# Second attention of a decoder layer: order of its last softmax steps, and form of the routing LayerNorm

### Which function is being tuned?

```python
# second block: 16 heads of 16 features, 120 keys
attn = einsum('bhqd,bhkd->bhqk', qh * scale, kh)
m = max(attn, axis=-1, keepdims=True); e = exp(attn - m)
attn = e / (exp(-m) * 0 + 1.0 + sum(e, axis=-1, keepdims=True))
x = x + (attn @ vh) @ Wp.T + bp
# third block
y = layernorm(x)                                  # (x - mean) / sqrt(var + 1e-5)
xn = y / maximum(norm(y), 1e-12) * 16 * gamma
logits = einsum('bnd,esd->bnes', xn, sn)          # dispatch: softmax over n; combine: softmax over (e, s)
# ... slots, two matmuls with an exact gelu between them, combined, added to x
```

### What was edited?

GpSimd makes the one of step g + 1 ahead of multiplying step g; before, it did so behind it. VectorE inverts steps 20, 22 and 23 earlier in its order, and takes over the copies of steps 19 and 22 from ScalarE. Of the last step ScalarE multiplies three heads (before two), GpSimd one. TensorE transposes steps 22 and 23 ahead of the contexts of the second tile, whose projection is no longer parted, and runs fewer products of zeros: none ahead of the transposes of steps 21 to 23, 4 (before 8) ahead of step 20, and 11 (before 15) behind the transposes of the first routed tile. The routing LayerNorm computes (x - mean) * gamma without the powers (`centred`), and multiplies by the two factors of a row afterwards. GpSimd's second `scales` stands ahead of the first `split_xn3`.

```diff
--- before.py
+++ after.py
@@ -42,7 +42,8 @@
 EPS = 1e-5
 SCALE = HD ** -0.5
 RING = 2
-ACT_COPIES = (1, 2, 3, 11, 13, 15, 19, 22, 23)
+ACT_COPIES = (1, 2, 3, 11, 13, 15, 23)
+LAST_BY_ACT = 3
 OUT_PLACES = 3
 ROWS = 4
 DMA = 16
@@ -383,7 +384,7 @@
                 pool.wait_ge(rsum_ready, g + 1)
                 groups, size = (2, S) if g < PAIRS else (GH, SK)
 
-                own = slice(GH // 2 if g == STEPS - 1 else 0, groups)
+                own = slice(LAST_BY_ACT if g == STEPS - 1 else 0, groups)
                 rows = prob[:, g % ROWS, :groups * size].rearrange("p (s j) -> p s j", s=groups)[:, own]
                 nc.gpsimd.tensor_tensor(rows, rows, along(rsum[:, g % ROWS, own], "p (s a) -> p s a", (P, own.stop - own.start, size), a=1),
                                         ALU.mult).then_inc(norm_ready, 1)
@@ -467,25 +468,25 @@
             add_bias(xbp, 1, 0)
             one_and_zero(16)
             inverse_std(1, 1)
+            one_and_zero(17)
             normalise(16)
-            one_and_zero(17)
             add_bias(xbp, 1, 1)
+            one_and_zero(18)
             normalise(17)
-            one_and_zero(18)
+            one_and_zero(19)
             normalise(18)
-            one_and_zero(19)
+            one_and_zero(20)
             normalise(19)
-            one_and_zero(20)
+            one_and_zero(21)
             normalise(20)
-            one_and_zero(21)
+            one_and_zero(22)
             normalise(21)
-            one_and_zero(22)
+            one_and_zero(23)
             normalise(22)
-            one_and_zero(23)
             normalise(23)
             scales(0)
+            scales(1)
             split_xn3(0)
-            scales(1)
             split_xn3(1)
 
 
@@ -630,7 +631,7 @@
 
                 act.wait_ge(rsum_ready, STEPS)
                 r = (STEPS - 1) % ROWS
-                for s in range(GH // 2):
+                for s in range(LAST_BY_ACT):
                     rows = prob[:, r, s * SK:(s + 1) * SK]
                     m = nc.scalar.activation(rows, rows, ACT.Copy, scale=rsum[:, r, s:s + 1])
                 m.then_inc(norm_ready_act, 1)
@@ -692,12 +693,10 @@
             exponentials(20)
             exponentials(21)
             exponentials(22)
-            copy_prob(19)
             exponentials(23)
             normalise_last()
-            copy_prob(22)
+            copy_prob(23)
             copy_last_ctx(0)
-            copy_prob(23)
             copy_last_ctx(1)
             for t in range(T):
                 split_xt3(t)
@@ -886,16 +885,19 @@
                 nc.vector.tensor_tensor(X[:, t, :], bank[5][:, t * D:(t + 1) * D], X[:, t, :], ALU.add).then_inc(x_ready, 1)
                 dve.drain()
 
+            def centred(t):
+
+                nc.vector.scalar_tensor_tensor(xl[:, t, :], X[:, t, :], mean_var[:, 2, t, 0:1], gamma, ALU.subtract, ALU.mult).then_inc(xl_ready, 1)
+
             def routed(t):
 
                 dve.wait_ge(root_ready, t + 1)
                 nc.vector.tensor_scalar(clamped[:, t:t + 1], powers[:, t, 1:2], powers[:, t, 0:1], 1e-12, ALU.mult, ALU.max).then_inc(clamped_ready, 1)
-                nc.vector.tensor_scalar(xl[:, t, :], X[:, t, :], mean_var[:, 2, t, 0:1], powers[:, t, 0:1], ALU.subtract, ALU.mult).then_inc(xl_ready, 1)
                 dve.wait_ge(clamped_ready, t + 1)
                 nc.vector.reciprocal(inv[:, t:t + 1], clamped[:, t:t + 1]).then_inc(inv_ready, 1)
                 dve.wait_ge(xl_ready, t + 1)
                 dve.wait_ge(inv_ready, t + 1)
-                nc.vector.scalar_tensor_tensor(xn3[:, t, :], xl[:, t, :], inv[:, t:t + 1], gamma, ALU.mult, ALU.mult).then_inc(xn3_ready, 1)
+                nc.vector.tensor_scalar(xn3[:, t, :], xl[:, t, :], powers[:, t, 0:1], inv[:, t:t + 1], ALU.mult, ALU.mult).then_inc(xn3_ready, 1)
 
             def copy_ctx(layer, t):
 
@@ -1015,20 +1017,24 @@
             inverse(19)
             maximum(21)
             maximum(22)
+            inverse(20)
             copy_prob(18)
-            inverse(20)
             maximum(23)
             inverse(21)
+            copy_prob(19)
             copy_prob(20)
             inverse(22)
-            copy_prob(21)
             copy_ctx(1, 0)
             inverse(23)
+            copy_prob(21)
+            copy_prob(22)
             residual(1, 0)
             statistics(2, 0)
+            centred(0)
             routed(0)
             residual(1, 1)
             statistics(2, 1)
+            centred(1)
             split_xt3(0)
             routed(1)
             split_xt3(1)
@@ -1467,18 +1473,17 @@
             scores(23)
             transpose_prob(18, 4)
             transpose_prob(19)
-            transpose_prob(20, 8)
-            transpose_prob(21, 8)
+            transpose_prob(20, 4)
             contexts(1, 0, 1)
-            transpose_prob(22, 4)
+            transpose_prob(21)
             projection(1, 0)
+            transpose_prob(22)
+            transpose_prob(23)
             contexts(1, 1, 0)
-            transpose_prob(23, 4)
-            projection(1, 1, (0,))
             contexts(1, 1, 1)
-            projection(1, 1, (1,))
+            projection(1, 1)
             routed_t(0)
-            keep_warm(15, bank[7])
+            keep_warm(11, bank[7])
             routed_t(1)
             keep_warm(3, bank[1])
```

### Where does the old version spend its time?

The page is one execution under the profiler, slowest core; times in us unless marked ns, Lnnn a source line. Parts: engine busy times, 40 slices in busy tenths (PEclk is TensorE's granted clock), DMA queues, the critical chain, the costliest instruction groups (busy, mean ns, idle before and its releaser), DMA issues.

```text
span 171.5 us, 4085 instructions; the slowest of 8 cores (167.0 to 171.5 us)
## 1 busy us (share of the span) xinstructions
PE 160.1 (93%) x1588; PEld 139.2 (81%) x1588; DVE 99.4 (58%) x226; ACT 110.0 (64%) x340; POOL 85.1 (50%) x76
## 2 busy tenths in 40 slices
PE   7699899999998898979999999998999999999993
PEld 7579567778677746568589889998999999999992
DVE  4398975467389677663364785766552433524353
ACT  2278568997558567492321995599978577786700
POOL 4289047976546116554131000992287394673900
PEclk9999999999999997895799999999999999999999
DMA  5899999700000079999910000000398994000001
GB/s 79 244 294 294 322 275 316 242 21 0 4 0 4 6 220 244 292 283 310 309 62 4 0 0 0 4 0 0 101 359 242 313 321 140 0 4 0 0 0 61
DMA packets 13842, 23.02 MB, mean 134 GB/s; under 512 B 768, under 2 KB 10880, under 8 KB 13696
## 3 DMA queue, kind: packets, MB, share of 16 engines
q1 hardware_dynamic: 13824, 22.77, 44.3%
HBM read 22.51 MB, written 0.26 MB: 133 GB/s over the span
## 4 chain that ended last, share of the span: by engine, by line
PE 63%; ACT 15%; DVE 12%; issue 3%; DMA 2%; POOL 2%; DVEq 1%; SPq 0%
PE banks L1559 12%; PE banks L112 8%; PE banks L113 8%; PE banks L114 8%; PE banks L1232 6%; PE banks L1292 4%; PE banks L1321 3%; ACT col_prob L714 2%; ACT prob L565 2%; PE banks L1295 2%; DMA x_res<-in_x 2%; PE banks L1137 2%; DVE neg_max L862 2%; PE banks L1374 2%; ACT log L720 2%
## 5 line engine op out<-in xcount | busy, mean ns | idle before, releaser
L388 POOL TENSOR_TENSOR prob<-prob,rsum 128x512 f32<-128x512 f32 (+2 forms) x24 | 24.0, 1008 | 22.7 <-DVE rsum L869 14.7
L565 ACT ACTIVATE prob<-banks,neg_max 128x256 f32<-128x256 f32 (+1 forms) x64 | 26.3, 436 | 6.4 <-DVE neg_max L862 5.9
L499 POOL TENSOR_TENSOR w_split_lo<-early_w,w_split_hi 128x2048 fp32r<-128x2048 f32 x4 | 19.1, 4788 | 19.1 <-DVE w_split_hi L1074 13.9
L1080 DVE TENSOR_TENSOR hid_lo<-banks,hid_hi 128x512 fp32r<-128x512 f32 x16 | 11.1, 692 | 24.7 <-ACT hid_hi L774 24.7
L499 POOL TENSOR_TENSOR w_split_lo<-late_w,w_split_hi 128x2048 fp32r<-128x2048 f32 x4 | 18.3, 4582 | 13.2 <-ACT w_split_hi L779 13.2
L769 ACT ACTIVATE banks<-banks,lasting 128x128 f32<-128x128 f32 x64 | 18.0, 348 | 3.0 <-PE banks L1559 2.7
L112 PE MATMUL banks<-w_split_hi,hid_hi 128*128 128x256 f32 x64 | 18.7, 292 | 0.5 <-DVE hid_lo L1080 0.5
L114 PE MATMUL banks<-w_split_lo,hid_hi 128*128 128x256 f32 x64 | 18.1, 283 | 0.0
L113 PE MATMUL banks<-w_split_hi,hid_lo 128*128 128x256 f32 x64 | 18.1, 283 | 0.0
L862 DVE TENSOR_REDUCE neg_max<-banks 128x2 f32<-128x512 f32 (+1 forms) x24 | 15.6, 672 | 3.9 <-PE banks L1232 2.5
L1559 PE MATMUL banks<-inp,early_w 128*128 128x128 f32 x128 | 14.9, 275 | 0.0
(11 more groups left out here) (172 smaller groups left out, 406.9 us busy)
## 6 DMA issues: line engine op xcount, KB each, us to landing
early_w<-in_w SPq DMA_DIRECT2D x8, 1024.0 KB, 12.6
late_w<-in_w SPq DMA_DIRECT2D x8, 1024.0 KB, 15.5
slot_emb<-in_slot_embeds SPq DMA_DIRECT2D x1, 1024.0 KB, 14.7
b<-in_b SPq DMA_DIRECT2D x1, 1024.0 KB, 6.9
cross_kv<-in_cross_kv SPq DMA_DIRECT2D x1, 641.0 KB, 9.9
cross_q<-in_cross_q SPq DMA_DIRECT2D x1, 641.0 KB, 11.8
queries<-in_queries SPq DMA_DIRECT2D x1, 384.0 KB, 5.1
values<-in_values SPq DMA_DIRECT2D x1, 384.0 KB, 7.3
```

What stands on the lines that cost most here:

```text
L388: nc.gpsimd.tensor_tensor(rows, rows, along(rsum[:, g % ROWS, own], "p (s a) -> p s a", (P, own.stop - own.start, size), a=1), ALU.mult).t ...
L499: nc.gpsimd.tensor_tensor(part.lo[:], w2_of(e), part[:].hi_value(), ALU.subtract).then_inc(w2_lo, 1)
L565: m = nc.scalar.activation(prob[:, r, s * size:(s + 1) * size], score_bank(g)[:, s * size:(s + 1) * size], ACT.Exp, bias=neg_max[:, r, s:s ...
L1080: nc.vector.tensor_tensor(part.lo, hidden_bank(e, n), part.hi_value(), ALU.subtract).then_inc(h_lo, 1)
```

### What were the times without the change?

| | |
|---|---|
| time, median of 3 runs | 172.65 us (172.16 to 186.4) |
| the profiled execution: its own time, and span of its slowest core | 173.32 us, 171.5 us (core 7) |
| spans of the 8 cores in it | 167.0 to 171.5 us |
| busy of that span | TensorE 93%, its weight loads 81%, ScalarE 64%, VectorE 58%, GpSimd 50% |
| chain of work that ended last | PE 63%, ACT 15%, DVE 12%, issue 3%, DMA 2%, POOL 2% |
| granted TensorE clock, mean of each core | 1.000 on cores 0, 1, 2, 4; 0.998 on 6; 0.988 on 5; 0.980 on 3; 0.970 on 7 |

### What did the forecast say?

Small waits from engine to engine, no engine full, were taken to bind the stretch from the second attention's scores to the routing logits. Projection 2.7 us earlier, residual 0.2 later, LayerNorm 0.3 gained: 172.65 - 2.8 is about 169.8 us, range 167.3 to 172.6.

### Did it help?

New time over old: 0.971, so faster.

| | before | changed |
|---|---|---|
| time, median | 172.41 us (four: 171.92, 172.16, 172.65, 186.4) | 168.19 us (four: 167.32 to 168.58) |
| ratio | | 0.971, 95% interval 0.967 to 0.975 |
| slowest core of the profiled execution | 171.5 us | 166.2 us |
| median of its eight cores | 168.0 us | 165.2 us |

An execution counts as slow when one die ends over 1% behind the other at a lower clock, or when its time is over 1.5% above the fastest; that of 186.4 us and the profiled one of the kernel before (173.32 us) are such, and ratios and compared times are of the others.

The account below looks back on a forecast made before the run.

Parts of the forecast that it names:

- The exponentials set the pace: Second attention's last steps: with the ones ahead, the round trip leaves the path and the exponentials bind instead.
- the last step's exponentials: On ScalarE, which loses a copy: they start and end about 0.5 us earlier, near 75.6 us.
- the projection: Last projection of the second attention: near 79.5 us instead of 82.26, 2.7 us earlier.
- The second residual: After the second attention: delayed 0.2 us by VectorE's work on the first tile.
- The routing LayerNorm: Ahead of the routing logits: takes the 0.41 us of xl off the path behind the powers, about 0.3 us net.
- Behind the logits: From the logits to the end: nothing waits for loads, so the 2.8 us should arrive nearly whole.
- the round trip of GpSimd's one, VectorE's inverse and GpSimd's multiplication: Steps 20 to 23: multiplications about 1.75 us apart though one takes 0.99; ones ahead take this wait off the path.
- a danger: Second attention through logits: fewer fillers lower most cores' clock, some 6 us lost, 176 us; expected only partly; slower 0.06.
- ScalarE's third head of the last step: Second attention's last step: three heads instead of two cost ScalarE 0.34 us more.

### Why the sum held for a core at full clock, and the time still fell further

The kernel became 2.9% faster (ratio 0.971, 0.967 to 0.975; medians 172.41 and 168.19 us, which alone are 2.4%). The forecast was 169.8 us, 2.8 us less. Two causes add up, and the forecast's sum had only the first. The time lies inside the forecast's range (167.3 to 172.6 us), but what carried it below 169.8 us was no term of the sum, and the forecast held a time within 2% of the old one for likelier than a larger gain (0.57 against 0.37).

**The main cause: a shorter chain on every core, 2.7 us.** On cores at full clock the stretch from the first exponential of step 16 to the first maximum of the routing logits took 28.11 us before and 25.40 us changed. The forecast worked this out as 2.8 us, and most of its steps held. The exponentials set the pace, as it said: the last step's exponentials start 0.62 us earlier on that scale, and VectorE's addition behind them now waits 0.64 us for ScalarE. The last copy of the second tile's contexts, ahead of its last projection, is 2.75 us earlier (2.7 us forecast for the projection). The second residual gives back 0.19 us of it, behind VectorE's work on the first tile (0.2 us forecast). The routing LayerNorm returns 0.15 us (0.3 us forecast): 2.75 - 0.19 + 0.15 = 2.71 us. Behind the logits nearly nothing ate the gain: from their first maximum to the end of the core it took 77.6 to 77.8 us before and 77.7 to 78.1 us changed.

**The parts are worth it only together.** GpSimd's ones, to which VectorE adds the sums, gained 0.15 us when moving them ahead of the multiplications was the only edit; moved back behind them in the changed kernel they cost 0.9 us. The new orders of VectorE, ScalarE and TensorE alone gained 0.6 us. The zeros that the change dropped (products on TensorE that nobody reads) cost 1.3 us when put back into the changed kernel, where TensorE has no idle time for them. The forecast's first reason was the round trip of GpSimd's one, VectorE's inverse and GpSimd's multiplication: "With the ones ahead, that round trip leaves the path". It was right as a wait, but was no bound by itself. With the ones moved alone, VectorE's last inverse stood behind its copies, one of which waited 0.94 us for TensorE's transposes, and ScalarE's last multiplication started only 0.29 us earlier, against 1.96 us with the whole change.

**The step that failed: the clock, left out of the sum.** The forecast saw that one core of the kernel before had been granted a clock of 0.53 between 76 and 82 us, where another had 1.00, and took it only as a danger: fewer zeros, more idle time, a lower clock on single cores. It came out the other way. The time is that of the slowest of eight cores, and the slowest core of the kernel before was one that had fallen to 1.2 GHz in the changed stretch, at 66 us for some 0.9 us and at 76 us for some 3.2 us. In its profile the slowest core ended at 171.5 us and the median core at 168.0, and the stretch took the slowest 32.17 us, 4.06 us more than a core at full clock. In the changed kernel's profile all eight cores took 25.39 to 25.41 us, and the slowest ended at 166.2 us, the median at 165.2. The distance of the slowest from the median core shrank from 3.5 to 1.0 us; with the 2.8 us of the median core that is the 5.3 us between the two slowest cores. The profiled execution before took 173.32 us, 0.9 us over the median, so part of its 3.5 us may be that execution's alone. The term missing from the sum is 1.4 us between the medians of the times (4.2 - 2.8) and 2.1 us by the ratio (4.9 - 2.8).

**That the change and not luck raised the clock** rests on counts and on spans. A fall between 74 and 86 us, which costs a core some 3.1 us, showed on 3 of the 16 profiled cores that ran the old orders with the old zeros (one in the kernel before, two in that kernel with GpSimd's ones alone moved) and on 0 of 40 that ran the new orders, with or without the ones moved, with the old zeros or with none ahead of the transposes. Cores of one execution share a chip, so these counts are weaker than as many separate trials. Over all compared executions 12 of 56 cores of the kernel before had a mean clock under 0.985, and 0 of 32 of the changed kernel, on different occasions. On the occasion of the 12 of 56, the changed kernel with the old zeros had 0 of 24 and with the ones behind the multiplications 2 of 32; over every execution on record these are 29 of 104, 1 of 32 and 2 of 32. The bound matters: five of the 32 cores of the changed kernel stand at 0.986 or 0.987, one of which, in the profile, had fallen at 7 to 11 and after 164 us, outside the changed stretch. There the slowest core ended on average 4.4 us behind the median core in the kernel before, 1.3 us in the changed kernel with the old zeros and 1.5 us with the ones behind. The number of zeros isn't what decides there: with the old zeros in the new orders none of 16 cores fell. Which of the orders does it wasn't isolated: with the orders of VectorE, ScalarE and TensorE alone no profiled core fell there, but the slowest core had fallen at 32 to 36 us, and the times (171.07 to 172.74 us beside 171.18 and 173.67) overlap. With more zeros in the old order none of eight fell there either.

**Smaller misses inside the sum.** The routing LayerNorm was to give 0.3 us behind GpSimd's powers and gave 0.08 there: from the powers of the second tile to the first maximum of the logits 4.62 us before, 4.54 changed. Another 0.07 us was gained between the second residual and the powers. The multiplication taken off the path saved about a quarter of a us, but the powers themselves took 0.87 us instead of 0.70, while VectorE ran the new operation on x and gamma beside them from 82.60 to 83.08 us. In the kernel with the orders alone, which keeps the old LayerNorm, the powers took 0.70 to 0.71 us on all eight cores, and about 0.88 us in each variant with the new one. That the operation beside them is the reason was argued; no run moved it alone. The Trainium skill's page "SBUF — State Buffer", section "SBUF: two separate sides", says that a VectorE operation with two SBUF inputs and a GpSimd operation that reads SBUF exclude each other. The trace agrees in direction; it shows the powers 0.17 us longer, not begun after the other's end (82.76 us against 83.08). ScalarE's third head of the last step cost 0.28 us (0.96 instead of 0.68), near the 0.34 forecast.

### What carries over to other kernels?

When the metric is the slowest of eight cores, read the clock of every core before summing: a stretch in which one core runs at 1.2 GHz is worth its own term, with a sign that can be either way. Where several engines hold a chain at nearly the same places, price an edit against the others: here moving GpSimd's ones was worth 0.15 us alone and 0.9 us among the rest. Products of zeros are free only in idle time, so count them again after each reordering.

### What did the runs show of the hardware?

The same kernel in the same execution kept 2.4 GHz on one core and fell to 1.2 GHz on another: in the kernel before with GpSimd's ones alone moved, TensorE of cores 0 and 4 had been busy 10.01 us of the 12 up to 74 us on both, and over the next 12 us the granted clock was 1.00 and 0.72, the latter with some 7 us at 0.50. The Trainium skill's page "TensorE: Matmul & The Clock Gate", section "What's actually happening", says that the chip's watch on TensorE runs freely, so that the place of a change of clock differs from run to run; these two cores are compatible with that, but no run here isolates it.

Eight products of zeros, free in time, made a fall of the clock in a stretch rarer: in the changed kernel without them (and without eight more, later) five of eight cores fell between 62 and 74 us, with them none of eight, and over the six profiled kernels that have them 5 of 48. In the next 12 us, without zeros ahead of the transposes and with TensorE busy 10.09 us of 12, none fell. So the share of busy time over 12 us doesn't tell which stretch falls: in the kernel before with GpSimd's ones alone moved, the stretch was busier (10.62 us of 12 on core 0), and two of its eight cores fell there. Nor do a few sparse us tell it: from 72.03 us core 4 without the zeros was busy 0.57, 0.39, 0.74 and 0.96 us of four us and kept its clock; the core that fell had been busy 0.65, 0.88, 0.65 and 0.81.
